# One order of steps for each engine, loads in halves on two queues, and buffer fills behind the statistics, in a causal attention and FFN block

### Which function is being tuned?

```python
xn = layernorm(x)
q, k, v = split(xn @ w_qkv.T + b_qkv)            # 16 heads of 16
q, k = rope(q, k)
s = where(causal, q @ k.T / 4, -inf)             # 1024 x 1024 for each head
attn = (softmax(s) @ v) @ w_out.T + b_out
gate = softmax(xn @ router_w.T + router_b)       # 8 experts, rounded to bf16
ffn = xn @ base_w.T + base_b + 2 * ((xn @ lora_A) x lora_B, weighted by gate)
out = x + attn + ffn
```

### What does the change do?

The common table is gone. Each engine has an order of its own as a list of words: a kind and its batch and index; S, M, P, X and K are the score pass, max bank, PV unit, exponential and mask, numbered as they come. The waits are by semaphore values derived from the position of a step in the order of its own producer. Loads: ScalarE's queue issues half of `wqk` and the first halves of cos and sin, SyncE the rest; the weights of the later stages come behind the second batch's first x block. Each of the two first stack halves is issued by SyncE for tile 0 and by ScalarE for tile 1. GpSimd fills two of the `ks` buffers before its four first steps (ST) and two much later. Which engine does a few of the steps changes too (for one, the split of batch 0's last products). Core of the diff:

```diff
-PROLOGUE = [
-    ("stats", 0, 0), ("stats", 0, 1), ("norm", 0, 0), ("norm", 0, 1), ("stats", 0, 2), ("stats", 0, 3), ("norm", 0, 2), ("T", 0, 0),
...
-SLOT_TASKS = [
...
-MAX_COUNTS = (
...
+TENSOR = steps("""
+    T0.0 T0.1 QK0.0 QK0.1 T0.3 V0.0 V0.7 V0.1 V0.3 T0.2 V0.6 QK0.2 QK0.3 V0.2 QK0.5 V0.4 V0.5 QK0.4 M*3 QK0.6 M*3 VB0.0 MT0.0 M*7 S M S M S M S M P M S
+    M*3 P M MT0.1 QK0.7 M*2 P M*2 S M S M S M S GT0.0 S M F0.0 S M P S M F0.2 S M P S M F0.3 S M P S M F0.1 T1.0 M S M P S M MT0.2 T1.1 P M*2 P M P M S
...
+SCALAR = steps("""
+    T0.0 T0.1 T0.3 T0.2 V0.3 V0.7 V0.0 FS0.1 V0.1 C0.1 V0.6 V0.2 V0.5 V0.4 GE0.0 FS1.1 QK0.6 X*8 C0.2 X*2 QK0.7 X E0.0 X*7 GT0.0 X*12 N1.0 X N1.1 T1.0
...
+VECTOR = steps("""
+    ST0.0 ST0.1 N0.0 N0.1 ST0.3 ST0.2 N0.3 QK0.0 QK0.1 R0.0 C0.0 N0.2 L0.0 QK0.2 QK0.3 R0.1 QK0.5 L0.1 ST1.1 GL0.0 QK0.4 M*3 G0.0 M*3 ST1.0 VB0.0 MT0.0
...
+GPSIMD = steps("""
+    ON0.0 ON0.1 ST0.0 ST0.1 ST0.3 ST0.2 R0.2 VB0.0 K*5 ST1.0 K BI0.3 K*3 BI0.0 L0.2 K BI0.2 ON0.2 R0.3 L0.3 BI0.1 ST1.1 K*5 BI1.0 K*6 ON0.3 K ST1.2 K*4
...
+SYNC = steps("""
+    LX1.0 LW0.0 W0.0 LX1.1 FS0.0 W0.1 FS1.0 MT0.0 SK0.1 MT0.1 LX1.3 LX1.2 W0.2 W0.3 SK0.2 HO0.0 MT0.2 HO0.1 SK0.3 SU0.0 W1.0 MT0.3 W1.1 HO1.0 HO1.1
...
+        def load_tables(eng):
+            eng.dma_start(wqk[:, :, 0:2, :], wqk_in[:, :, 0:2, :]).then_inc(wqk_landed[0], 16)
+            for dst, src in ((cos, cos_in), (sin, sin_in)):
+                eng.dma_start(dst[:, 0:HALF], src[:, 0:HALF]).then_inc(tables_landed[0], 16)
...
+        def load_first(eng, half, t):
+            eng.wait_ge(ones_ready, turn(GPSIMD_AT, "ON", 0, 0))
+            wait_parts(eng, half)
+            load_tile(eng, 0, 0, t, slice(half * HALF, (half + 1) * HALF), stack_landed[0] if half else first_landed)
...
             def start():
                 load_x(0, 0)
                 load_x(0, 1)
-                sp.dma_start(wqk[:], wqk_in).then_inc(wqk_landed, 16)
+                sp.dma_start(bqk[:], bqk_in).then_inc(bqk_landed, 16)
                 load_x(0, 2)
                 load_x(0, 3)
-                for dst, src in ((bqk, bqk_in), (cos, cos_in), (sin, sin_in)):
-                    sp.dma_start(dst[:], src).then_inc(tables_landed, 16)
+                for dst, src in ((cos, cos_in), (sin, sin_in)):
+                    sp.dma_start(dst[:, HALF:T], src[:, HALF:T]).then_inc(tables_landed[1], 16)
                 sp.dma_start(wv[:], wv_in).then_inc(wv_landed, 16)
-                for b in range(1, B):
-                    for c in range(4):
-                        load_x(b, c)
+                sp.dma_start(wqk[:, :, 2:4, :], wqk_in[:, :, 2:4, :]).then_inc(wqk_landed[1], 16)
...
-                for g in range(QUADS):
-
-                    nc.gpsimd.memset(ks[g][:].bitcast(f32), 1.0).then_inc(ones_ready, 1)
...
+            def ones(g):
+
+                nc.gpsimd.memset(ks[g][:].bitcast(f32), 1.0).then_inc(ones_ready, 1)
```

More of the change, by code:

```diff
@@ L50 @@
 PT_RING = 12
-LAG = 3
 WARM_UP = 32
-PV_AT = [(u[3][-1] + LAG) % NREG for u in PV_UNITS]
+UNITS_Q = len(PV_UNITS)
 HALF_END = [max(u[3][-1] for u in PV_UNITS if u[0] == h) for h in range(2)]
@@ L168, in drainer @@
-def drainer(step):
[L169 to L201, removed]
@@ L204, in tasks_of @@
[L204 to L212, removed]
-OPERATION = {step: n for n, step in enumerate(OPERATIONS)}
-NPRO = sum(1 for step in steps_of(-1) if step[0] == "MAX" or step[0] in DRAINER)
-NTAIL = sum(1 for s in range(-1, TAIL) for step in steps_of(s) if step[0] == "MAX" or step[0] in DRAINER)
@@ L216, with stack_landed_at, steps @@
-NEND = sum(1 for s in range(-1, ALL_SLOTS) for step in steps_of(s) if step[0] == "MAX" or step[0] in DRAINER)
+def stack_landed_at(q):
+    return 16 * STACK_DMAS * (q // QUADS + 1)
+NUMBERED = ("S", "M", "P", "X", "K")
+def steps(text):
+    found, number = [], dict.fromkeys(NUMBERED, 0)
+    for word in text.split():
+        kind = word.rstrip("0123456789.*")
+        rest = word[len(kind):]
+        if kind in NUMBERED:
+            for _ in range(int(rest[1:] or 1)):
+                found.append((kind, 0, number[kind]))
+                number[kind] += 1
+        else:
+            one, other = rest.split(".")
+            found.append((kind, int(one), int(other)))
+    return found
@@ new lines @@
+""")
+TENSOR_AT, SCALAR_AT, VECTOR_AT, GPSIMD_AT, SYNC_AT = ({step: n for n, step in enumerate(order)} for order in (TENSOR, SCALAR, VECTOR, GPSIMD, SYNC))
+assert [sum(1 for step in order if step[0] == kind) for order, kind in ((TENSOR, "S"), (TENSOR, "M"), (TENSOR, "P"), (VECTOR, "M"), (SCALAR, "X"), (GPSIMD, "K"))] == [
+    ALL_SLOTS, ALL_MAX, B * QUADS * UNITS_Q, ALL_MAX, 2 * ALL_SLOTS, B * QUADS * DIAG]
+DRAINER = {"T": "act", "GT": "act", "V": "act", "VB": "dve", "F": "dve", "O": "dve", "MT": "dve", "SS": "dve", "SV": "act"}
@@ new lines, in drainer, with turn, norm_turn, product_turn @@
+def drainer(step):
+    return ("dve" if step in VECTOR_AT else "act") if step[0] == "QK" else DRAINER.get(step[0])
+def turn(order, kind, b, idx):
+    at = order[kind, b, idx]
+    return sum(1 for step, n in order.items() if step[0] == kind and n <= at)
+def norm_turn(b, c):
+    return turn(VECTOR_AT, "N", b, c) if b == 0 else 4 + turn(SCALAR_AT, "N", b, c)
+def product_turn(b, u):
+    return sum(1 for step in GPSIMD if step[0] == "R" and ("QK", step[1], 2 * step[2]) in SCALAR_AT and GPSIMD_AT[step] <= GPSIMD_AT["R", b, u])
@@ L217, with operations_before @@
+OPERATIONS = [step for step in TENSOR if step[0] == "M" or step[0] in DRAINER or step[0] == "QK"]
+OPERATION = {step: n for n, step in enumerate(OPERATIONS)}
+LAST_MAX = TENSOR_AT["M", 0, ALL_MAX - 1]
+TAIL = sum(1 for step in TENSOR[:LAST_MAX] if step[0] == "S")
+def operations_before(step):
+    return sum(1 for other in TENSOR[:TENSOR_AT[step]] if other in OPERATION)
+NPRO, NTAIL, NEND = operations_before(("S", 0, 0)), operations_before(("S", 0, TAIL)), operations_before(("Z", 0, 0))
 RING = 1 + MAX_RING
@@ L242, with last_in_bank @@
 EXP_BEFORE = [max((m for m in range(n) if EXP_BANK[m] == EXP_BANK[n]), default=None) for n in range(2 * ALL_SLOTS)]
-def last_user(bank, before):
+def last_in_bank(bank, before):
     return max((m for m in range(before) if bank in PLACE[m]), default=None)
-BEFORE = [sorted({m for bank in PLACE[n] if (m := last_user(bank, n)) is not None}) for n in range(len(OPERATIONS))]
-FILLED = [sum(1 for m in range(n + 1) if OPERATIONS[m][0] != "MAX") for n in range(len(OPERATIONS))]
-DRAINED = [sum(1 for m in range(n + 1) if drainer(OPERATIONS[m]) == drainer(OPERATIONS[n])) for n in range(len(OPERATIONS))]
-ORDER = {(kind, b, idx): n for n, (_, kind, b, idx) in enumerate(TASKS) if kind != "MAX"}
-assert all(OPERATION[step] < OPERATION["T", 1, 0] for step in OPERATIONS if step[0] in ("QK", "V", "F") and step[1] == 0)
-assert all(ORDER["gates", 0, 0] < ORDER["V", 1, i] for i in range(BLK)) and all(ORDER["norm", 0, c] < ORDER["stats", 1, d] for c in range(4) for d in range(4))
-def turn(kind, b, idx):
-    return sum(1 for (k, *_), n in ORDER.items() if k == kind and n <= ORDER[kind, b, idx])
-def product_turn(b, u):
-    units = sorted((v for v in ORDER if v[0] == "rotated" and v[1:] not in ON_VECTOR["products"]), key=ORDER.get)
-    return units.index(("rotated", b, u)) + 1
+BEFORE = [sorted({m for bank in PLACE[n] if (m := last_in_bank(bank, n)) is not None}) for n in range(len(OPERATIONS))]
+FILLED = {step: sum(1 for other in OPERATIONS[:n + 1] if other[0] != "M") for n, step in enumerate(OPERATIONS)}
+DRAINED = {}
+for _order, _engine in ((SCALAR, "act"), (VECTOR, "dve")):
+    _drains = [step for step in _order if step[0] != "M" and step in OPERATION and drainer(step) == _engine]
+    DRAINED |= {step: n + 1 for n, step in enumerate(_drains)}
+assert all(OPERATION[step] < OPERATION["T", 1, 0] for step in OPERATIONS if step[0] in ("QK", "V", "F") and step[1] == 0)
+assert all(VECTOR_AT["N", 0, c] < VECTOR_AT["ST", 1, d] for c in range(4) for d in range(4))
 def attention_ffn_block(nc, x_in, wqk_in, bqk_in, wv_in, bvb_in, br_in, base_in, wout_in, lora_in, bo_in, bb_in, cos_in, sin_in, out):
@@ L353, in attention_ffn_block @@
         pv_ps = ctx.enter_context(nc.psum_tensor("pv_ps", [P, HALF], f32))
-        wqk_landed = sem("wqk_landed")
-        tables_landed = sem("tables_landed")
+        wqk_landed = [sem(f"wqk_landed{group}") for group in range(GROUPS)]
+        bqk_landed = sem("bqk_landed")
+        tables_landed = [sem(f"tables_landed{half}") for half in range(2)]
         wv_landed = sem("wv_landed")
@@ L414, in wait_drained @@
         def wait_drained(eng, kind, b, idx):
-            n = OPERATION[kind, b, idx]
-            if kind == "MAX":
+            if kind == "M":
                 eng.wait_ge(max_reduced, idx + 1)
             else:
-                eng.wait_ge(drained[drainer((kind, b, idx))], DRAINED[n])
+                step = kind, b, idx
+                eng.wait_ge(drained[drainer(step)], DRAINED[step])
```

(226 more changed lines are left out.)

186 lines of the change are left out of this document (59 added, 127 removed), and 19 rows, old and new, of tables (MAX_COUNTS, PROLOGUE, SLOT_TASKS).

### What does the profiler show before the change?

The page is one execution under the profiler, slowest core; times in us unless marked ns, Lnnn a source line. Parts: engine busy times, 40 slices in busy tenths (PEclk is TensorE's granted clock), DMA queues, the critical chain, the costliest instruction groups (busy, mean ns, idle before and its releaser), DMA issues.

```text
span 392.0 us, 6788 instructions; the slowest of 8 cores (380.5 to 392.0 us)
## 1 busy us (share of the span) xinstructions
PE 343.9 (88%) x2463; PEld 182.4 (47%) x2463; DVE 247.7 (63%) x365; ACT 187.6 (48%) x372; POOL 126.3 (32%) x247
## 2 busy tenths in 40 slices
PE   3697797888988989899889978879999998899997
PEld 3345453443655434354325424434655553445455
DVE  2584695867357768767778777455397877531313
ACT  1114014254125575655567764384255566557950
POOL 9400145284103254355326503122142033035030
PEclk9589656675789999999999999695699998999999
DMA  7926609031840045151650285776601100110103
GB/s 197 309 75 154 166 15 150 1 109 54 152 66 4 15 93 87 41 180 41 116 85 23 60 119 152 179 107 115 105 16 41 44 5 16 48 52 7 40 2 107
DMA packets 19392, 32.80 MB, mean 84 GB/s; under 512 B 3728, under 2 KB 9104, under 8 KB 19360
## 3 DMA queue, kind: packets, MB, share of 16 engines
q1 hardware_dynamic: 19360, 32.38, 36.6%
HBM read 19.55 MB, written 10.60 MB: 77 GB/s over the span
## 4 chain that ended last, share of the span: by engine, by line
PE 66%; DVE 14%; DMA 6%; SPq 5%; ACT 3%; POOL 3%; issue 2%; ACTq 0%; POOLq 0%; DVEq 0%
PE pv_ps L837 16%; PE banks L810 12%; DVE pmax L1117 10%; PE banks L768 10%; PE banks L696 8%; PE banks L727 5%; PE banks L740 3%; PE banks L775 3%; ACT pt L992 2%; DMA rsum_dram<-su_inv 2%; PE banks L703 2%; PE banks L728 2%; DVE rot L1060 2%; POOL ks L1291 2%; DMA su<-oev 2%
## 5 line engine op out<-in xcount | busy, mean ns | idle before, releaser
L992 ACT ACTIVATE pt<-banks 128x512 f32<-128x512 f32 x288 | 153.3, 602 | 119.9 <-PE banks L810 119.0
L1117 DVE TENSOR_REDUCE pmax<-banks 128x2 f32<-128x1024 f32 (+2 forms) x192 | 173.3, 952 | 57.3 <-PE banks L775 37.7
L1262 POOL TENSOR_SCALAR_AFFINE_SELECT pt<-pt 128x256 f32<-128x256 f32 (+1 forms) x160 | 57.0, 361 | 146.2 <-ACT pt L992 142.6
L768 PE MATMUL banks<-ks,qs 48*128 48x512 f32 (+3 forms) x384 | 84.5, 444 | 15.6 <-DVE pmax L1117 7.7
L810 PE MATMUL banks<-qs,ks 50*128 50x512 f32 (+3 forms) x384 | 85.4, 427 | 7.4 <-ACT pt L992 3.2
L837 PE MATMUL pv_ps<-pt,v_aug 128*17 128x512 f32 (+3 forms) x768 | 84.1, 527 | 1.2 <-ACT oev L996 1.2
L810 PEld LDWEIGHTS banks<-qs,ks 50*128 50x128 f32 x384 | 41.9, 196 | 60.9 <-ACT pt L992 33.3
L768 PEld LDWEIGHTS banks<-ks,qs 48*128 48x128 f32 x384 | 44.3, 213 | 44.8 <-DVE pmax L1117 21.9
L696 PE MATMUL banks<-xnT,wqk 128*128 128x512 f32 x64 | 38.5, 740 | 3.3 <-DVE pmax L1117 1.7
L775 PE MATMUL banks<-maskb,identb 64*128 64x128 bf16 (+1 forms) x512 | 37.8, 226 | 0.0
L837 PEld LDWEIGHTS pv_ps<-pt,v_aug 128*17 128x17 f32 x768 | 15.9, 98 | 24.2 <-issue 17.6
(11 more groups left out here) (102 smaller groups left out, 241.3 us busy)
## 6 DMA issues: line engine op xcount, KB each, us to landing
parts_dram<-high SPq DMA_DIRECT2D x8, 512.0 KB, 4.2
parts_dram<-rot SPq DMA_DIRECT2D x8, 512.0 KB, 5.0
ks<-parts_dram SPq DMA_DIRECT2D x14, 256.0 KB, 6.3
qs<-parts_dram SPq DMA_DIRECT2D x14, 256.0 KB, 7.3
ks<-parts_dram SPq DMA_DIRECT2D x18, 128.0 KB, 5.7
qs<-parts_dram SPq DMA_DIRECT2D x18, 128.0 KB, 6.2
x<-x_in_dram SPq DMA_DIRECT2D x8, 256.0 KB, 8.5
oc<-oev SPq DMA_DIRECT2D x56, 32.0 KB, 2.2
```

The costliest lines, as they stand in the source:

```text
L768: last = nc.tensor.matmul(banks[:, PLACE[OPERATION["MAX", 0, n]][t], at:at + w], qs[g][rows, pair, i * P:(i + 1) * P], ks[g][rows, pair, k ...
L992: nc.scalar.activation(pt[n % PT_RING][:], banks[:, EXP_BANK[n], :], ACT.Exp, scale=SCORE_SCALE).then_inc(exped, 1)
L1117: last = nc.vector.tensor_reduce(pmax[:, pair:QH:PAIRS, i, c], banks[:, first:first + 2, at:at + w], AX, ALU.max)
L1262: nc.gpsimd.affine_select(out=blocks, in_=blocks, compare_op=ALU.is_ge, fill=0.0, base=0, pattern=[[0, n], [1, P]], channel_multiplier=-1) ...
```

### What were the times without the change?

| what | value |
|---|---|
| time, median of 3 runs | 390.95 us (388.35 to 396.3) |
| the profiled execution's own time | 393.96 us |
| its span, slowest core / fastest core | 392.0 / 380.5 us |
| TensorE busy | 343.9 us (88%) |
| VectorE busy | 247.7 us (63%) |
| ScalarE busy | 187.6 us (48%) |
| GpSimd busy | 126.3 us (32%) |
| granted TensorE clock, 10 to 20 us | 0.58 |
| granted TensorE clock, 20 to 40 us | 0.91 to 0.94 |
| granted TensorE clock, 40 to 110 us | 0.61 to 0.67 |
| granted TensorE clock, 110 to 250 us | 0.96 to 1.00 |
| VectorE busy of the 15 us from 40 to 55 us | 12.60 us |

### What was expected?

The prediction took TensorE, busy for 88% of the span, to bound the kernel. It summed 391.0 - 3.5 - 1.5 - 2.5 - 1.0 = 382.5 us, range 374 to 391.

### Did it help?

New time over old: 0.907, so faster.

The changed kernel takes 354.32 us (median of 4 runs, 351.85 to 372.87) against 393.62 us for the kernel before beside it: a ratio of 0.907, with a 95% interval of 0.896 to 0.919. The profiled execution has a span of 351.9 us on its slowest core, 338.5 us on its fastest.

What follows compares the result with a forecast made beforehand.

Steps and rivals of the forecast that it cites:

- a term priced at 1 us: Behind the first max bank: the free orders and later loads pull both ways, counted as 1 us of gain.
- waits for maxima of two lines: TensorE's waits for VectorE's maxima: 7.7 us at the max banks and 3.3 us at the FFN, which orders can shorten or lengthen.
- 7.5 us at the start: Chain up to the first max bank: fills 3.5 us, warmer clock 1.5 us and split stack issue 2.5 us earlier.
- The first max bank: End of the start's chain: all three start terms lie ahead of it, so it should start near 31.5 us.
- The 3.5 us of the two fills: GpSimd at the start: two of four ks fills ahead bring normalisation, transposes and first projections 3.5 us earlier.
- The 1.5 us of a warmer clock: First projection matmuls: a shorter gap behind the warm-up brings back part of 3.0 us, counted as 1.5 us.
- the 2.5 us for the split issue: First stack's DMA: issuing is two thirds of 7.5 us; on two queues 2.5 us less.
- The rival: New orders make TensorE wait three times as long for maxima, 22 us more, giving 405 us; slower by over 2%: chance 0.08.

### Why was the prediction wrong?

The direction was right (faster by over 2%), the size was not: 382.5 us was forecast, with a range of 374 to 391, and 354.3 us was measured. Most of what the forecast counted on, 7.5 of its 8.5 us, was to come from the start, and that part did not come; the direction was right through a term priced at 1 us, which is luck.

**The cause of the outcome.** The gain comes from the new orders of steps behind the first score pass. With the loads and fills put back as they were, the kernel still takes 351.9 us against 394.1 us (ratio 0.890, interval 0.882 to 0.898); with the new start alone (new loads and fills, and new orders up to the first score pass, the old ones behind it), it takes 389.9 us (0.987, 0.978 to 0.995). And the orders have the gain only together. With one engine's steps put where the old common table had them and everything else new, the kernel takes 400.4 us for SyncE (the DMAs of its rows of maxima stand behind others, 29.1 us of waiting on TensorE) and 385.0 us for GpSimd (late masks, 25.9 us); with VectorE's and ScalarE's so placed 390.8 us; with TensorE's new order and the other four old 407.5 us; with TensorE's old and the others as new as it lets them be 435.7 us.

**The step that failed: the free orders were priced at 1 us.** The prediction took TensorE's waits for maxima of two lines, 11.0 us, as what the orders could act on, and let gain and loss nearly cancel, "since the loads that now come later and the free orders pull in both directions". Measured, medians of the cores: idle time of TensorE down 20.8 us, busy time lost to a low clock down 13.8 us, busy time at full clock down 8.9 us (6.7 us by an estimate that fills in missing clock records at the start). Three things were missed in it.
- All waits for maxima were 18.9 us, not the 11.0 us of the two lines named, and 14.4 us of them went. With the new start and the old orders they stayed, at 19.7 us. Waits that the sum left out went too, such as those for exponentials (3.2 us, now 0.6) and for a row of maxima (1.9 us, now none).
- A wait can cost more than its length. The profile before had the granted clock at 0.61 to 0.67 from 40 to 110 us with TensorE busy for 60 of 70 us, and the prediction read that stage as filled by VectorE. It was not: VectorE was busy for 12.6 of the first 15 us, but for 50.8 of the 70. In after the work from the first exponential to that of the next group runs at 0.90 in place of 0.74 and takes 56.2 us in place of 69.6 us, with 405 matmuls in place of 382. That waits bring the clock down is seen at one long wait in the kernel with SyncE's old order; for this stage, whose waits are short (2.2 us at most in the 70 us), it is inferred from the fall of both.
- The fall in busy time at full clock goes with TensorE's order, and it lies in the matmuls of the second score pass. Those take 64.9 to 65.4 us at full clock in the three kernels with the old order (before, new start alone, TensorE's order put back) and 57.8 to 59.1 us in the seven with the new one, also where the mixture was slower than the kernel before. What in the order shortens them was not isolated.

**The step that looked safe and gave nothing: 7.5 us at the start.** The first max bank was forecast near 31.5 us; it is at 39.4 us on the slowest core. The 3.5 us of the two fills came as priced at the first step of the normalisation and shrank behind it: 2.7 us at the projections, 1.4 us when the first parts of q and k had landed in DRAM, from where the stack is read. The 1.5 us of a warmer clock did not come: the first eight projection matmuls took 6.47 us (6.71 before; the medians of the cores are 5.7 us in both), though TensorE stood idle for only 2.1 us behind its warm-up (5.2 before). Of the 2.5 us for the split issue 1.2 us came: issuing took 1.8 us in place of 5.5, but first issue to last landing 6.3 us in place of 7.5. So the stack was there at 36.3 us in place of 38.9, and that was off the path, because TensorE had projections to do until 39.4 us, one more of them than before (1.9 us), and did not wait for the stack. The half that ScalarE issues held its drains back, which cost TensorE 2.53 us and then the clock. With the old loads and fills and the new orders the kernel is no slower (351.9 us), so of the start nothing is left at the end. The Trainium skill says in "DMA: Bandwidth & Descriptors", under "Issuing engines are not separate DMA queues", that DMAs started by different engines run on the same DMA engines and interleave, so that issuing from several saves only the time of issuing. The trace agrees: the second x load, issued at 1.30 us in both kernels, was used at 7.97 us in place of 4.99 us once two queues loaded beside each other.

**The rival** (three times the waits for maxima, 405 us) did not happen as the change was made, but the experiments show how near a loss of that size was, by another wait: with SyncE's old order the kernel took 400 us, and TensorE waited 29.1 us for the DMAs of the rows of maxima, while its waits for VectorE's maxima stayed at 3.4 us.

**Left open.** The old rule applied to an engine was made for another order of TensorE, so these kernels show that the five must match, not what each one's old order cost in the kernel before, where TensorE waited only 1.9 us for a row of maxima. The obvious rival explanation stands untested: whether separate orders were needed for the gain, or a common table with better slots would have done, wasn't tried; VectorE's drains and reductions follow TensorE's order in all but 12 of 186 places. Nor was the spacing of max banks tried apart from the lag of the PV units, which in the old order is 3 slots but for the last two units, and 0 to 5 in the new.

### What carries over to other kernels?

Price a reordering by all the idle time of the bounding engine and by the clock lost behind its waits, not by the two or three waits that the profile names first; here the clock gave back 13.8 us with 20.8 us of idle time. The share is not fixed: against after, SyncE's old order brought 28.5 us more idle time and 17.7 us more lost to the clock, GpSimd's 24.3 and 6.3 us. Orders of engines that feed each other are one object: moving a step on one of them asks for the mask, the drain and the DMA issue that belong to it to move too, and a DMA whose data TensorE needs next must not stand behind one that waits for something else. And a gain at the start counts only if the next thing the chain needs is not also made later: look at what stands between the earlier step and the first step of the main stage.

### What did the runs show of the hardware?

- A wait cost a second time through the granted clock: after an 8.53 us wait in the kernel with SyncE's order put back it stood at 0.50 for the following 4.0 us, in which TensorE was busy for 3.99 us.
- ScalarE, asked to issue half of the first stack, did nothing else until the issue was done: it had 5.64 us without an instruction (3.8 us until the parts had landed, 1.8 us of issuing), while its drains were due.
- Issuing the first stack from two queues took 1.8 us in place of 5.5, and brought the last landing only from 7.5 to 6.3 us behind the first issue.
- Eight projection matmuls take 3.67 us at full clock and 6.47 us at the start, and moving them 2.7 us earlier did not change that.
